# Split 65-column fp32 matmuls into halves of 64 weight columns, and pair two heads' feature matmuls over 64 rows

### Which function is being tuned?

```python
xn = _layernorm(x, axis=-1)
q, k, v = heads(xn @ Wq), heads(xn @ Wk), heads(xn @ Wv)      # 16 heads x 64
phi(a) = exp(a @ W_feat - 0.5 * sum(a * a)) / sqrt(128)       # 64 -> 128 features
# per head and token: S += outer(phi(k_t), v_t); z += phi(k_t)
# y_t = (phi(q_t) @ S) / (phi(q_t) @ z + eps)
s = concat(y) @ Wo
g = silu(shared_expert(xn) + sum over the top 2 of 8 experts(xn))
out = x + s * g
```

### What was edited?

Each 65-column matmul becomes two, one for each half of its weight's columns, which write the two halves of the output's partitions. The stack is laid out anew: both heads' q or k lie in one 128-row plane, both heads' squares in another, each filled by one instruction of 128 rows. The features of both heads are made together, as five pairs of matmuls over 64 rows (head 0 on rows 0 to 63, head 1 on rows 64 to 127, into two banks), all ahead of the output; the low part of the constant -0.5 is left out, being zero. Waits are adapted to this.

```diff
+        HALVES = (slice(0, P // 2), slice(P // 2, P))
...
-            sp.dma_start(wf_raw[HD:P, 1, :], W_feat).then_inc(wf_in, 16)
+            sp.dma_start(wf_raw[HD:P, 0, :], W_feat).then_inc(wf_in, 16)
...
-                    def low(rows, h):
-                        return nc.gpsimd.tensor_tensor(stack_lo[rows, s, h, :], squares[rows, s, :],
-                                                       stack_hi[rows, s, h, :].bitcast(F32), ALU.subtract)
-
-
-                    if not isinstance(slot_end, int) or slot_end > 1:
-                        pool.wait_ge(sq_low[0], slot_end - 1)
-                        pool.wait_ge(sq_low[1], slot_end - 1)
-                    pool.wait_ge(sq_high, slot_end * 2 - 1)
-                    low(slice(HD, P), 0).then_inc(sq_low[0], 1)
-                    if i >= 0:
-                        pool.wait_ge(sq_low[0], slot_end)
-                        pool.wait_ge(sq_high, slot_end * 2)
-                        low(slice(0, HD), 1).then_inc(sq_low[1], 1)
+                    pool.wait_ge(sq_high, slot_end)
+                    nc.gpsimd.tensor_tensor(stack_lo[:, s, 1, :], squares[:, s, :], stack_hi[:, s, 1, :].bitcast(F32),
+                                            ALU.subtract).then_inc(sq_low, 1)
...
+            def mm_halves(dst, cols, weights, moving, start, stop):
+
+                for half in HALVES:
+                    last = nc.tensor.matmul(dst[half, cols], weights[:, half], moving, start=start, stop=stop,
+                                            skip_group_check=True)
+                return last
...
-                def feature(h):
+                def features():
                     j = n + FEAT_AHEAD
                     s = (i + FEAT_AHEAD) % 2
-                    if h == 0:
-                        pe.wait_ge(q_low, j + 1)
-                    pe.wait_ge(sq_low[h], j + 1)
+
+                    def both(weights, moving, start=False, stop=False):
+                        for rows, h in HEADS:
+                            last = nc.tensor.matmul(FEAT[h][:, :], weights[rows, :], moving[rows, :], start=start, stop=stop)
+                        return last
+
                     if not isinstance(j, int) or j > 0:
-                        pe.wait_ge(phi_done, j * 2 + (h - 1))
-                    mm3(FEAT[h][:, :], wf_hi[:, h, :], wf_lo[:, h, :], stack_hi[:, s, h, :],
-                        stack_lo[:, s, h, :]).then_inc(feat_ready, 1)
+                        pe.wait_ge(phi_done, j * 2)
+                    pe.wait_ge(q_low, j + 1)
+                    both(wf_hi[:, 0, :], stack_hi[:, s, 0, :], start=True)
+                    both(wf_hi[:, 0, :], stack_lo[:, s, 0, :])
+                    both(wf_lo[:, 0, :], stack_hi[:, s, 0, :])
+                    pe.wait_ge(sq_low, j + 1)
+                    both(wf_hi[:, 1, :], stack_hi[:, s, 1, :])
+                    both(wf_hi[:, 1, :], stack_lo[:, s, 1, :], stop=True).then_inc(feat_ready, 2)
...
-                    feature(0)
+                    features()
 
                 if attends and i > 0:
                     pe.wait_ge(st_done, g * (NCHUNK - 1) + i)
                     for h in range(HG):
-                        nc.tensor.matmul(OUT[:, h * EV:(h + 1) * EV], phi[:, u, 0, h, c * P:(c + 1) * P],
-                                         state[:, i % 2, h, :], start=(h == 0), stop=False, skip_group_check=True)
+                        mm_halves(OUT, slice(h * EV, (h + 1) * EV), phi[:, u, 0, h, c * P:(c + 1) * P],
+                                  state[:, i % 2, h, :], start=(h == 0), stop=False)
 
                 if attends:
                     pe.wait_ge(masked, n + 1)
                     if c == 0:
                         pe.wait_ge(v_done, n + UNIT)
                     for h in range(HG):
-                        last = nc.tensor.matmul(OUT[:, h * EV:(h + 1) * EV], probs[:, h, :], v1[:, u, c, h, :],
-                                                start=(i == 0 and h == 0), stop=True, skip_group_check=True)
+                        last = mm_halves(OUT, slice(h * EV, (h + 1) * EV), probs[:, h, :], v1[:, u, c, h, :],
+                                         start=(i == 0 and h == 0), stop=True)
                     last.then_inc(outp_ready, 1)
-
-                if ahead(g, i, FEAT_AHEAD, slots):
-                    feature(1)
 
                 if attends and i < NCHUNK - 1:
                     pe.wait_ge(ktok_done, g * (NCHUNK - 1) + (i + 1))
                     for h in range(HG):
-                        last = nc.tensor.matmul(STATE[:, h * EV:(h + 1) * EV], k_tok[:, h, :], v1[:, u, c, h, :],
-                                                start=True, stop=True)
+                        last = mm_halves(STATE, slice(h * EV, (h + 1) * EV), k_tok[:, h, :], v1[:, u, c, h, :],
+                                         start=True, stop=True)
...
-                    nc.scalar.activation(squares[HD:P, s, :], proj_bank(i)[0:HD, :], ACT.Square)
-                    nc.scalar.activation(squares[0:HD, s, :], proj_bank(i)[HD:P, :], ACT.Square).then_inc(squared, 1)
+                    nc.scalar.activation(squares[:, s, :], proj_bank(i)[:, :], ACT.Square).then_inc(squared, 1)
+                    if i >= 0:
+                        nc.scalar.copy(stack_hi[:, s, 0, :], proj_bank(i)[:, :]).then_inc(q_high, 1)
                     act.wait_ge(squared, n + PROJ_AHEAD + 1)
-                    nc.scalar.copy(stack_hi[HD:P, s, 0, :], squares[HD:P, s, :]).then_inc(sq_high, 1)
-                    nc.scalar.copy(stack_hi[0:HD, s, 1, :], squares[0:HD, s, :]).then_inc(sq_high, 1)
-                    if i >= 0:
-
-                        for rows, h in HEADS:
-                            last = nc.scalar.copy(stack_hi[rows, s, h, :], proj_bank(i)[rows, :])
-                        last.then_inc(q_high, 1)
+                    nc.scalar.copy(stack_hi[:, s, 1, :], squares[:, s, :]).then_inc(sq_high, 1)
...
-            nc.vector.memset(wf_raw[HD:P, 0, :], -0.5)
-            nc.vector.memset(wf_raw[0:HD, 1, :], -0.5)
+            nc.vector.memset(wf_raw[:, 1, :], -0.5)
...
-                        for rows, h in HEADS:
-                            last = nc.vector.tensor_copy(stack_hi[rows, s, h, :], proj_bank(i)[rows, :])
-                        last.then_inc(q_high, 1)
+                        nc.vector.tensor_copy(stack_hi[:, s, 0, :], proj_bank(i)[:, :]).then_inc(q_high, 1)
                     vec.wait_ge(q_high, n + PROJ_AHEAD + 1)
-                    for rows, h in HEADS:
-                        last = nc.vector.tensor_tensor(stack_lo[rows, s, h, :], proj_bank(i)[rows, :],
-                                                       stack_hi[rows, s, h, :].bitcast(F32), ALU.subtract)
-                    last.then_inc(q_low, 1)
+                    nc.vector.tensor_tensor(stack_lo[:, s, 0, :], proj_bank(i)[:, :], stack_hi[:, s, 0, :].bitcast(F32),
+                                            ALU.subtract).then_inc(q_low, 1)
...
-                    s = (i + PROJ_AHEAD) % 2
-                    vec.wait_ge(sq_high, (n + PROJ_AHEAD + 1) * 2)
-                    nc.vector.tensor_tensor(stack_lo[0:HD, s, 1, :], squares[0:HD, s, :],
-                                            stack_hi[0:HD, s, 1, :].bitcast(F32), ALU.subtract).then_inc(sq_low[1], 1)
```

More of the change, by code:

```diff
@@ L202, in build @@
         q_high, q_low, squared, sq_high = sem("q_high"), sem("q_low"), sem("squared"), sem("sq_high")
-        sq_low = [sem("sq0_low"), sem("sq1_low")]
+        sq_low = sem("sq_low")
         feat_ready, phi_done = sem("feat_ready"), sem("phi_done")
@@ L359, in _ @@
                 sp.dma_start(be2_bd[n * E:(n + 1) * E, n, :], be2).then_inc(bd_in, 16)
-            for h in range(2):
-                sp.wait_ge(sq_low[h], KEPT)
+            sp.wait_ge(sq_low, KEPT)
             sp.wait_ge(feat_ready, 2 * KEPT)
@@ L471, in between @@
                 if -1 <= i < EARLY + 1:
-                    pool.wait_ge(sq_low[0], i + PROJ_AHEAD + 1)
-                    pool.wait_ge(sq_low[1], i + PROJ_AHEAD + 1)
+                    pool.wait_ge(sq_low, i + PROJ_AHEAD + 1)
                 if i == -1:
```

### What does the profiler show before the change?

How to read it: one execution, slowest core, us unless ns; L and a number is a source line. 1 busy time by engine, 2 the same in 40 slices (tenths; PEclk the granted TensorE clock), 3 DMA queues, 4 the chain that set the end, 5 groups by cost and what they waited for, 6 DMA issues and landing times.

```text
span 621.1 us, 12594 instructions
## 1 busy us (share of the span) xinstructions
PE 588.7 (95%) x4250; PEld 538.0 (87%) x4251; DVE 337.3 (54%) x848; ACT 453.7 (73%) x901; POOL 247.6 (40%) x231
## 2 busy tenths in 40 slices
PE   3999999999999999989999999799999999999996
PEld 2789899998878888869999999699999989898896
DVE  7856776554224555554455445344455445767754
ACT  4978778886526666668888888688888878877742
POOL 5246544667700000003433334233433335676654
PEclk9889999999999999999999999899999999999999
DMA  4107210002411122110000000000000000100102
GB/s 140 51 2 286 88 39 10 18 18 91 164 32 55 55 59 59 55 52 2 2 1 2 14 14 2 2 1 2 0 1 1 1 1 18 27 26 18 27 26 68
DMA packets 24587, 23.77 MB, mean 38 GB/s; under 512 B 3286, under 2 KB 20826, under 8 KB 24154
## 3 DMA queue, kind: packets, MB, share of 16 engines
q1 hardware_dynamic: 22490, 18.90, 9.6%
q0 software_dynamic: 2048, 4.20, 2.3%
HBM read 14.83 MB, written 8.26 MB: 37 GB/s over the span
## 4 chain that ended last, share of the span: by engine, by line
PE 80%; DVE 8%; ACT 7%; issue 2%; DMA 2%; POOL 1%; DVEq 0%; SPq 0%; ACTq 0%
PE bank L529 10%; PE bank L531 9%; PE bank L530 9%; PE bank L554 8%; PE bank L631 8%; PE bank L641 7%; PE bank L623 6%; PE bank L781 6%; PE bank L661 4%; PE bank L562 4%; PE bank L759 3%; PE bank L725 2%; DVE e_lo L1009 2%; ACT e_hi L855 2%; PE bank L653 2%
## 5 line engine op out<-in xcount | busy, mean ns | idle before, releaser
L446 POOL TENSOR_TENSOR e_lo<-e_b,e_hi 64x512 fp32r<-64x512 f32 x122 | 155.6, 1275 | 336.3 <-ACT e_hi L850 310.3
L1009 DVE TENSOR_TENSOR e_lo<-bank,e_hi 64x512 fp32r<-64x512 f32 x128 | 88.1, 688 | 28.4 <-ACT e_hi L855 27.3
L1023 DVE TENSOR_SCALAR den<-bank 128x4 f32<-128x4 f32 x64 | 10.4, 162 | 144.3 <-PE bank L631 144.3
L833 ACT ACTIVATE area<-bank 128x512 f32<-128x512 f32 x128 | 70.1, 596 | 7.1 <-PE bank L531 5.5
L554 PE MATMUL bank<-area 128*128 128x128 f32 x512 | 69.9, 280 | 4.9 <-issue 3.1
L631 PE MATMUL bank<-v,small 128*128 128x65 f32 x512 | 67.9, 276 | 4.1 <-DVE small L998 4.1
L855 ACT CAST e_hi<-bank 64x512 fp32r<-64x512 f32 x116 | 67.4, 581 | 2.1
L554 PEld LDWEIGHTS bank<-area 128*128 128x128 f32 x512 | 63.4, 195 | 5.6 <-issue 4.0
L631 PEld LDWEIGHTS bank<-v,small 128*128 128x128 f32 x512 | 62.5, 192 | 5.6 <-DVE small L998 5.1
L623 PEld LDWEIGHTS bank<-small,area 128*128 128x128 f32 x480 | 62.6, 191 | 5.1
L641 PEld LDWEIGHTS bank<-v,small 128*128 128x128 f32 x480 | 62.6, 191 | 4.9
(11 more groups left out here) (178 smaller groups left out, 1247.6 us busy)
## 6 DMA issues: line engine op xcount, KB each, us to landing
x_ring<-x_slots SPq DMA_DIRECT2D x39, 64.0 KB, 1.8
y_slots<-y_ring SPq DMA_DIRECT2D x39, 64.0 KB, 1.5
e_raw<-L_ffn_We SPq DMA_DIRECT2D x8, 256.0 KB, 3.8
x_slots<-be_bd SPq DMA_DIRECT2D x2, 1024.0 KB, 5.6
e_b<-L_ffn_be SPq DMA_DIRECT2D x1, 2048.0 KB, 9.2
x_sb<-L_attn_x SPq DMA_DIRECT2D x4, 256.0 KB, 4.4
out<-x_sb SPq DMA_DIRECT2D x3, 256.0 KB, 2.3
w_raw<-L_attn_Wq SPq DMA_DIRECT2D x4, 128.0 KB, 2.1
```

Source lines behind the costliest of these rows:

```text
L446: return nc.gpsimd.tensor_tensor(stack_lo[rows, s, h, :], squares[rows, s, :], stack_hi[rows, s, h, :].bitcast(F32), ALU.subtract)
L833: nc.scalar.activation(phi[:, u, b // 2, b % 2 * 2 + h, :], FEAT[h][:, :], ACT.Exp).then_inc(phi_done, 1)
L1009: last = nc.vector.tensor_tensor(stack_lo[rows, s, h, :], proj_bank(i)[rows, :], stack_hi[rows, s, h, :].bitcast(F32), ALU.subtract)
```

### How long did it take before?

| what | value |
|---|---|
| median of 3 runs | 623.0 us (622.62 to 623.61) |
| the profiled execution, span | 621.1 us |
| busy PE / PEld / DVE / ACT / POOL | 588.7 / 538.0 / 337.3 / 453.7 / 247.6 us |
| PE's share of the chain that ended last | 80% |
| 65-column matmuls, passes on PE | L623 480, L631 512, L641 480; mean 268, 276, 268 ns |
| their weight loads (128 columns) on PEld | mean 191, 192, 191 ns |
| feature matmuls, 512 columns (e_hi, e_lo) | 3 lines, 128 each; mean 441, 398, 395 ns |
| ScalarE and VectorE pieces of 64x512 (squares, high and low parts) | 581 to 688 ns each |
| GpSimd low parts of 64x512 (L446) | 122, mean 1275 ns |

### What was expected?

The prediction took TensorE to bound the 7.12 us attention steps. It summed 0.4 + 0.31 - 0.3, about 0.4 us a step, 26 us over 64 steps, with the prologue 28 us less: 595 us, range 552 to 640 us.

### What happened to the run time?

New time over old: 0.8892, so faster.

The kernel takes 552.48 us (552.32 to 554.7, 4 runs) against 622.81 us before (619.79 to 623.61, 4 runs): a ratio of 0.8892, with a 95% interval of 0.8871 to 0.8913, or 70 us less. That is just inside the low end of the range, and two and a half times the forecast gain of 28 us.

The account below looks back on a forecast made before the run.

Parts of the forecast that it names:

- a third of the halves' full gain, 0.4 us: 65-column groups of an attention step: likeliest case, splitting into column halves saves 0.4 us of 2.54 us a step.
- The case of full overlap: 65-column groups: if 64-column loads into the two column halves overlap fully, 1.27 us a step goes, time near 545 us.
- The other side, a pace set by issue near 65 ns a half: 65-column groups: issuing load and matmul sets the pace, 0.58 us more a step, about 659 us; slower given 0.28.
- Features and shape changes: Attention step: five concurrent feature pairs save 0.31 us; three changes of array shape cost an estimated 0.1 us each.
- the lighter work is off that path except in the prologue, 2 us: ScalarE, VectorE and GpSimd: their lighter work lies off TensorE's path in attention steps; only the prologue gains, 2 us.
- The feared wait on y's chain: Output division on VectorE: losing the second feature group as cover takes back some full-overlap gain; no size given.

### Why was the prediction wrong in size?

The forecast was faster, 595 us, by overlapping loads of the two column halves, and that mechanism was the right one; the measured 552.5 us lies 42 us below. Its size was wrong, and so was one premise, on the other engines.

**The main cause of the gain is the halves.** With the 65-column matmuls made whole again in the new kernel it took 622.5 us: the 70 us were lost, some 4 us of them in one slow step, a standstill and a stretch at 1.2 GHz, that the whole passes do not explain. In the trace the three groups of a step fall from 2.54 us to 1.55 us, because the two column halves of the array load and multiply at the same time: a half on its own steps by about 55 ns, two neighbours in different halves by 58 ns the pair (65 ns with the ways into and out of the shape), a whole pass by 105 ns. Sorting the halves so that neighbours mostly share a side, with the same matmuls, brought the groups back to 2.06 us and the time to 584.0 us. The Trainium skill's page "TensorEngine Tiling (Array Packing)", section "Key Properties", says that different tiles can run their loads and matmuls in parallel; the trace agrees, with loads into both halves that start in the same 0.01 us. The halves pay only where the other engines keep up: split alone in the old kernel they gained 16 us, and the second failed step below says what held the rest.

**The step that failed first: "a third of the halves' full gain, 0.4 us".** The prediction read that loading 128 weight columns sets the pace of a whole pass, and took a third of what full overlap of 64-column loads would save. The bound itself was well read: loads of 128 columns 110 ns apart, and at most 1.27 us a step to be had. But the third was a compromise between full overlap and none, not a reading of a row; measured were 0.99 us of the 1.27 us. The difference of 0.59 us makes 38 us over 64 steps, nearly the whole miss. The case of full overlap was also added up wrong: 1.27 + 0.31 - 0.3 us a step and 2 us for the prologue give 84 us less, 539 us, not the 545 us that it names.

**The other side, a pace set by issue near 65 ns a half, did not come.** A half took 32 ns, and with the weights cut into quarters a load with its matmul took 16 ns, at 1.52 us for the groups instead of 1.55 us. Since smaller loads and more instructions left the pass near 65 ns, neither sets it any longer. What remains is the streaming of 65 columns: fp32 passes of 512 columns in the same trace follow each other after 0.43 us, 0.84 ns a column, so 65 columns take an estimated 54 ns, against 58 ns a pair inside a group. No run varied the number of columns.

**Features and shape changes came out as sized, the second by luck.** Five pairs of feature matmuls at 0.23 us are 1.17 us, 0.31 us less, as forecast. Against that stand about 0.09 us at the end of the projection, 0.10 us in the first pair, 0.10 us before the first half and 0.04 us after the last: 0.33 us, where three changes of array shape (whole array, row halves, column halves, whole array) at 0.1 us were forecast. The 0.1 us had been taken from the 0.08 us by which the old kernel's second feature group exceeds its first, and no shape changes there: its first load stood behind the eight short passes. The 1.55 us of the groups holds some more of the shape's price, the difference between 65 and 58 ns a pair. So 0.99 + 0.31 - 0.33 = 0.97 us, and the trace shows 0.95 us a step. The same section of the Trainium skill says that a change of tiling mode drains TensorE; the trace agrees, with 0.04 to 0.10 us at each border. The pairs alone are no gain: in the run with whole 65-column matmuls a step took 7.29 us, 0.17 us more than before, since three whole groups back to back took 2.73 us instead of 2.54 us; before, a long matmul had stood ahead of two of them, during which their first load ran.

**The second step that failed: "the lighter work is off that path except in the prologue, 2 us".** The prediction took TensorE as the bound of every step and the work saved on ScalarE, VectorE and GpSimd as worth nothing in it. It was off the path of a free step (one without a wait) of 7.12 us, not of one of 6.17 us. With ScalarE's and VectorE's work put back into pieces of 64 rows, and TensorE's program unchanged, the new kernel took 573.4 us, 20.9 us more. ScalarE then has 23.6 us of work in four steps; TensorE's own four steps take 24.7 us, and once in four steps it waits 0.7 us for the exponentials. This is also why the halves alone, in the old kernel, gave only 16 us (605.5 us): two visits to the halved shape made a free step 6.53 us, ScalarE held every fourth at 7.08 us, and in the last group, the last 16 steps, waits and a stretch at 1.2 GHz took all that the halves gave. Moving the second head's features ahead of the output brought the free step to 6.2 us, yet the time only to 595.9 us. These 21 us are no further term beside the halves' 0.99 us; they are what must be in place for that term to show. Even the old step was not everywhere bound by TensorE: three steps of the last group took 8.4 to 8.5 us, and the new kernel has none of these. The prologue gave 3.8 us.

**The feared wait on y's chain did not come.** The division of the output on VectorE lost the second feature group as cover; in the trace after, TensorE waits for it 0.3 us in all of groups 1 to 3.

Left open in part: of the 22.5 us between the old stacks with halves and features together (595.9 us) and the new stacks in pieces (573.4 us), free steps of 6.20 and 6.16 us explain some 3 us. The rest lies at the start (step 0 at 37.8 against 33.0 us), in group 0 (100.8 against 96.8 us from first to last score), and in the last group (103.5 against 93.1 us). At the start the granted clock of the first fell to 1.2 GHz from 28.7 to 32.0 us, much as in the kernel before; that of the second did not. In the last group the features of the first wait 6.9 us, the longest of these waits for GpSimd's low parts, which it makes in two pieces of 64 rows; those of the second, with one piece of 128 rows, wait 0.3 us. So GpSimd's pieces are the likely cause there, but they were not run by themselves.

### What carries over to other kernels?

Where matmuls of few moving columns are paced by loading 128 weight columns, as the loads 110 ns apart showed here for 65 columns, split the weights into column halves and let neighbours alternate between the halves: here a pass fell from 105 to 65 ns, and quarters gave only 0.03 us a step more. Gather what runs in one array shape in one place, as each border cost up to 0.10 us. Before pricing such a change, set the other engines' work per step against the new step, not the old one: 23.6 us of ScalarE in four steps were hidden at 28.5 us and held the kernel back by 21 us at 24.7 us.

### What did the runs show of the hardware that was not expected?

- Matmuls of different column halves did not keep the program's order: sorted by side, a load of the next group started at 405.96 us, ahead of loads of the group before it at 406.02 and 406.07 us. The matmuls that they feed changed places in the same way. Each half behaved like a queue of its own.
- A load and a matmul over 32 weight columns followed each other every 16 ns (64 in 1.03 us), so twice the instructions cost nothing on TensorE.
- In the start-up stage of the kernel before, the granted clock fell to 0.59 of 2.4 GHz between 28 and 32 us, that is to the level of 1.2 GHz for most of that stretch, though TensorE had been busy in all of the 4 us before; in the kernel after it stayed at 1.00 there. It fell again from 38.1 to 41.5 us, in the first step, where the kernel after stayed at 1.00 too. Why was not tried; the first fall is part of the 3.8 us, as its 512-column matmuls followed each other there after 0.43 us instead of 0.23 us.
